# Two attention softmaxes left undivided, shares applied to the sums, one score shift after the other

## The chip, the cores and the metric

The program runs on all 8 cores of one Trainium2 chip. Each core takes 4 of the 32 images and the whole of the weights; the cores don't talk to each other. The metric is the device time of the slowest core in microseconds, the median of several executions.

## The reference, cut to what matters

A small vision transformer: patch embedding, attention, expert layer, attention, quantised gated layer. The change is in the two attentions, each with 12 heads of 16 and 36 tokens per image.

```python
# attention 0
qkv = (x @ w_qkv).reshape(B, N, 3, H, hd)
attn = jnp.einsum('bhqd,bhkd->bhqk', q, k) * scale
attn = attn + jnp.einsum('bhqd,qkd->bhqk', q, emb_k) * scale
attn = jax.nn.softmax(attn, axis=-1)
out = jnp.einsum('bhqk,bhkd->bhqd', attn, v)
out = out + jnp.einsum('bhqk,qkd->bhqd', attn, emb_v)
return out.transpose(0, 2, 1, 3).reshape(B, N, C) @ w_proj + b_proj

# attention 1 (rotary q and k, causal, one sink per head)
att = jnp.where(causal[None, None], att, -jnp.inf)
att = jnp.concatenate([sink_col, att], axis=-1)
att = jax.nn.softmax(att, axis=-1)[..., 1:]
y = jnp.einsum('bhqk,bhkd->bhqd', att, v)
y = (y.transpose(0, 2, 1, 3).reshape(B, T, C) @ W_proj + b_proj) * rezero
```

## The kernel before

A core's 4 images are worked as two pairs (p = 0, 1) of 72 tokens, each pair with four PSUM banks of its own (0 to 3, 4 to 7). For a pair, TensorE (PE) makes the scores of all heads, VectorE (DVE) takes the row maximum and subtracts it, ScalarE (ACT) takes the exponential, DVE sums the rows, inverts the sums and multiplies the probabilities by them; PE transposes the probabilities, they are copied out of PSUM, and PE makes the weighted sums with the values. DVE does all this for pair 0 and then for pair 1, and PE follows. In attention 0 the sums of both pairs then go through 13 products by position class (`by_classes`), and the result OT0 through the output projection; in attention 1 the sums go straight to the projection. Each engine runs its own list of instructions in order and waits on semaphores; GpSimd (POOL) rounds the weights of the last layer beside attention 1 and then adds the bias to h2, which `attended_again` waits for. `stay_warm` issues 128x512 bf16 products of zeros whose results nobody reads.

Of the kernel before, what the change touches and what calls it, by code (L numbers as in the profile page):

```python
# [177 lines left out]
class Attention:  # L178
# [7 lines left out]
    def __init__(self, nc, tag, sem, sb, ps, ident, QT, KT, va, UT, start, sinks=None):  # L186
        self.nc, self.ps, self.ident, self.QT, self.KT, self.va, self.UT = nc, ps, ident, QT, KT, va, UT
        self.start, self.sinks = start, sinks
        self.probs = [sb(f"{tag}_probs{p}", [128, HEADS * QW]) for p in range(GROUPS)]
        self.pt = [sb(f"{tag}_probs_by_key{p}", [128, HEADS // 2, 128]) for p in range(GROUPS)]  # L190
        self.top, self.den = sb(f"{tag}_row_max", [128, GROUPS, HEADS]), sb(f"{tag}_row_sum", [128, GROUPS, HEADS])
        self.sink_part = sb(f"{tag}_sink_part", [128, GROUPS, HEADS])
        self.cleared, self.scored, self.shifted = sem(f"{tag}_cleared"), sem(f"{tag}_scored"), sem(f"{tag}_shifted")
        self.steps, self.exp_ready = sem(f"{tag}_softmax_steps"), sem(f"{tag}_exp")
        self.sink_exp, self.probs_ready = sem(f"{tag}_sink_exp"), sem(f"{tag}_probs")
        self.turned, self.turned_copied = sem(f"{tag}_turned"), sem(f"{tag}_turned_copied")
        self.summed, self.sums_copied = sem(f"{tag}_summed"), sem(f"{tag}_sums_copied")
        self.n = 0
# [21 lines left out]
    def turn(self, pe, p):  # L220
        pe.wait_ge(self.probs_ready, p + 1)
        for n in range(HEADS // 2):
            pair = self.probs[p][:, n * 128:(n + 1) * 128]
            out = self.ps[:, self.BANK[p] + n // 4, n % 4 * 128:(n % 4 + 1) * 128]
            last = self.nc.tensor.transpose(out, pair, self.ident[:, :])  # L225
            if n == 3:
                last.then_inc(self.turned, 1)
        last.then_inc(self.turned, 1)
# [3 lines left out]

    def weighted_sums(self, pe, p):
        pe.wait_ge(self.turned_copied, 2 * p + 2)
        for g in range(HG):
            for bb in range(PER):
                for j in range(4):
                    row, jj, quad = QW * (j % 2), j // 2, HP * out_quadrant(j)
                    at = g * GT + bb * TOK
                    out = self.ps[quad:quad + HP, self.BANK[p] + 2 + j % 2, at:at + TOK]  # L240
                    last = self.nc.tensor.matmul(out, self.va[row:row + TOK, p * PER + bb, 2 * g + jj, :],
                                                 self.pt[p][row:row + TOK, 2 * g + jj, QW * bb:QW * bb + TOK],
                                                 start=True, stop=True)
        last.then_inc(self.summed, 1)
# [37 lines left out]
    def normalise(self, dve, p):  # L282
        nc, den = self.nc, self.den[:, p, :]
        dve.wait_ge(self.exp_ready, p + 1)
        nc.vector.reduce_sum(self.by_head(den), self.probs_of(p), AX.X).then_inc(self.steps, 1)  # L285
        self.n += 1
        dve.wait_ge(self.steps, self.n)
        if self.sinks is not None:
            dve.wait_ge(self.sink_exp, p + 1)
            nc.vector.tensor_tensor(den, den, self.sink_part[:, p, :], ALU.add).then_inc(self.steps, 1)  # L290
            self.n += 1
            dve.wait_ge(self.steps, self.n)
        nc.vector.reciprocal(den, den).then_inc(self.steps, 1)
        self.n += 1
        dve.wait_ge(self.steps, self.n)
        dve.wait_ge(self.cleared, GROUPS)
        nc.vector.tensor_tensor(self.probs_of(p), self.probs_of(p), spread(self.by_head(den), 3, TOK),  # L297
                                ALU.mult).then_inc(self.probs_ready, 1)

    def copy_turned(self, eng, copy, p, half):  # L300
        eng.wait_ge(self.turned, 2 * p + half + 1)
        first, last = 4 * half, (4, HEADS // 2)[half]
        copy(self.pt[p][:, first:last, :].rearrange("k n q -> k (n q)"),  # L303
             self.ps[:, self.BANK[p] + half, 0:(last - first) * 128]).then_inc(self.turned_copied, 1)

    def copy_sums(self, eng, copy, p, half):
        eng.wait_ge(self.summed, p + 1)
        rows = slice(64 * half, 64 * (half + 1))
        copy(self.UT[rows, :, group(p)], self.ps[rows, self.BANK[p] + 2 + half, 0:HG * GT].rearrange(
            "f (g q) -> f g q", g=HG)).then_inc(self.sums_copied, 1)  # L310

    def vector(self, dve, values_copied, sums_alone=False):
        copy = self.nc.vector.tensor_copy
        self.shift(dve, 0)
        self.normalise(dve, 0)

        dve.wait_ge(values_copied, 1)
        self.shift(dve, 1)
        self.normalise(dve, 1)
        self.copy_sums(dve, copy, 0, 1)  # L320
        self.copy_turned(dve, copy, 1, 1)
        if not sums_alone:
            self.copy_sums(dve, copy, 1, 1)

    def scalar(self, act, copy_values, meanwhile=None, sums_alone=False):

        copy = self.nc.scalar.copy
        self.scalar_exp(act, 0)
        copy_values()
        self.copy_turned(act, copy, 0, 0)  # L330
        self.copy_turned(act, copy, 0, 1)
        self.scalar_exp(act, 1)
        if meanwhile is not None:
            meanwhile()
        self.copy_sums(act, copy, 0, 0)
        self.copy_turned(act, copy, 1, 0)
        self.copy_sums(act, copy, 1, 0)
        if sums_alone:
            self.copy_sums(act, copy, 1, 1)

    def await_sums(self, eng, p):
        eng.wait_ge(self.sums_copied, 2 * p + 2)
# [26 lines left out]
def program(nc, ins, shapes, ins_types, out):  # L369
    with ExitStack() as ctx:  # L370
# [85 lines left out]
        for pack in EARLY_PACKS:  # L456
# [43 lines left out]
                          (held["identb"][:, :], held["mask1"][:, :]), held["sinks"])  # L500
# [88 lines left out]
        VBANK, VCOL = Attention.BANK[1] + 3, 512 - IMAGES * EC  # L589
# [4 lines left out]
        with nc.Block() as block:  # L594
# [29 lines left out]
            def _(pe):  # L624
# [16 lines left out]
                for p in range(GROUPS):  # L641
                    norm0.tensor(pe, p)
                await_pack(pe, "qkv0")
# [10 lines left out]
                def values(xnT, w, done):  # L654

                    for b in range(IMAGES):
# [18 lines left out]
                stay_warm(3, 7)  # L675
# [3 lines left out]
                values(xnT0, held["wv0"], v0_done)  # L679
                attn0.scores(pe, 1)  # L680
                pe.wait_ge(attn0.shifted, 1)
                stay_warm(2, attn0.BANK[0] + 3)
                for p in range(GROUPS):
                    attn0.turn(pe, p)
                    stay_warm(2, attn0.sums_bank(p))
                    pe.wait_ge(v0_ready, 1)
                    pe.wait_ge(tables_spread, ROWS_SPREAD)
                    attn0.weighted_sums(pe, p)
                    stay_warm((4, 2)[p], (0, 5)[p])
# [4 lines left out]
                by_classes(value_classes, UT0[:, :, :].rearrange("p g t -> p (g t)"), 0, o0_classed)  # L694

# [6 lines left out]
                stay_warm(2, 5)  # L702
                pe.wait_ge(o0_ready, 2)
                for p in range(GROUPS):
                    project_out(p, held["wp0"], OT0, out0_done)
# [150 lines left out]
                stay_warm(3, 7)  # L856
# [3 lines left out]
                values(xnT2, held["wv1"], v1_done)  # L860
                attn1.scores(pe, 1)
                pe.wait_ge(attn1.shifted, 1)
                stay_warm(5, attn1.BANK[0] + 3)
                attn1.turn(pe, 0)
                stay_warm(2, attn1.sums_bank(0))
                pe.wait_ge(v1_ready, 1)
                attn1.weighted_sums(pe, 0)
                stay_warm(4, 0)
                attn1.turn(pe, 1)
                attn1.await_sums(pe, 0)  # L870
                project_out(0, held["wp1"], UT1, out1_done)
                attn1.weighted_sums(pe, 1)
                stay_warm(2, 5)
                attn1.await_sums(pe, 1)
                project_out(1, held["wp1"], UT1, out1_done)
# [17 lines left out]
                stay_warm(20, 3)  # L893
# [13 lines left out]
            def _(act):  # L907
# [16 lines left out]
                def copy_values(attn, va, done, ready):  # L924
                    act.wait_ge(done, 1)
                    act.wait_ge(attn.scored, 2)
# [3 lines left out]
                def values0():  # L930
                    copy_values(attn0, va0, v0_done, v0_ready)
# [3 lines left out]
                act.wait_ge(o0_classed, 1)  # L935
                nc.scalar.copy(OT0[0:64, :, :].rearrange("f g t -> f (g t)"), head_columns(0)[0:64, :]).then_inc(o0_ready, 1)
# [61 lines left out]
                attn1.scalar(act, lambda: copy_values(attn1, va1, v1_done, v1_ready), sums_alone=True)  # L998
# [40 lines left out]
            def _(dve):  # L1039
# [5 lines left out]
                def embedded(p):  # L1045
# [14 lines left out]
                attn0.vector(dve, v0_ready)  # L1060
                dve.wait_ge(o0_classed, 1)
                nc.vector.tensor_copy(OT0[64:128, :, :].rearrange("f g t -> f (g t)"), head_columns(0)[64:128, :]).then_inc(
                    o0_ready, 1)
# [127 lines left out]
                attn1.vector(dve, v1_ready, sums_alone=True)  # L1191
# [348 lines left out]
```

## Time and profile before

| what | value |
|---|---|
| median of 3 runs (lowest, highest) | 119.97 us (119.94, 120.54) |
| the profiled execution: time, span of its slowest core | 119.79 us, 118.0 us |
| spans of the 8 cores | 116.9 to 118.0 us |
| granted TensorE clock, mean by core | 0.985 to 0.996 |
| busy share of the span: PE, DVE, ACT, POOL | 83%, 58%, 48%, 29% |
| attention 0: 21.0 to 36.7 us; PE, DVE, ACT busy | 13.40, 7.68, 6.07 us |
| attention 1: 86.0 to 103.0 us; PE, DVE, ACT, POOL busy | 14.00, 11.64, 8.20, 12.61 us |
| L570 (`stay_warm`) in all | x112, 29.7 us |
| chain that ended last, by engine | PE 53%, DVE 22%, ACT 12%, DMA 6%, issue 4% |

Times of the profile are microseconds from the first instruction of the slowest core; the span leaves out what the device time has around the program. A busy PE includes the products of zeros. The chain is followed back from the last instruction, at each step to what released it.

### The profile page before, as it was taken

Reading aid. Unit: us, or ns where it says so; the run is one execution under the profiler, and the core shown is the slowest. Engines: PE = TensorE matmul, PEld = TensorE weight load, DVE = VectorE, ACT = ScalarE, POOL = GpSimd, SP = SyncE. Lnnn points to the kernel's source line nnn. Section 1 sums busy time; section 2 is a strip of 40 time slices with the busy share of each in tenths; the row PEclk is TensorE's granted clock in tenths of the full one; section 3 lists DMA queues with packets and bytes.
Section 4 is the critical chain, followed back from the end, with each engine's and each line's share of the span. In section 5 each row is a group of like instructions: output and inputs, shape, how many; then the busy total and the mean of one; then the engine's idle time right before and its main releaser. Section 6 shows DMA issues by size and latency. Waiting matters only on the chain.

```text
span 118.0 us, 3369 instructions; the slowest of 8 cores (116.9 to 118.0 us)
## 1 busy us (share of the span) xinstructions
PE 98.4 (83%) x1455; PEld 66.5 (56%) x1469; DVE 68.8 (58%) x176; ACT 56.7 (48%) x106; POOL 34.3 (29%) x52
## 2 busy tenths in 40 slices
PE   6819699987799999889999799977999668999931
PEld 1507299754496465567866556643957246544321
DVE  5002602476403719899974978747227975776981
ACT  5000510635306238978747999264063234758620
POOL 8501388000000006605000000003999995003000
PEclk9999999999999999999999999999999999999997
DMA  3998153637336293760000000000000000000001
GB/s 71 217 253 314 40 186 103 258 108 253 111 94 267 67 387 160 266 254 6 0 6 6 3 0 6 0 0 0 8 0 6 0 0 6 0 0 3 0 0 38
DMA packets 2487, 10.31 MB, mean 87 GB/s; under 512 B 536, under 2 KB 1064, under 8 KB 1832
## 3 DMA queue, kind: packets, MB, share of 16 engines
q1 hardware_dynamic: 2472, 10.09, 25.6%
q8 instruction: 11, 0.18, 0.6%
q14 instruction: 4, 0.03, 0.1%
HBM read 9.98 MB, written 0.11 MB: 86 GB/s over the span
## 4 chain that ended last, share of the span: by engine, by line
PE 53%; DVE 22%; ACT 12%; DMA 6%; issue 4%; SPq 1%; DVEq 0%
PE banks L740 8%; PE banks L570 6%; DMA x_and_tok_w<-in_emb_dram 6%; PE banks L788 6%; PE banks L667 6%; PE banks L698 4%; ACT hidden L967 3%; PE banks L650 3%; PE banks L850 3%; PE banks L225 3%; PE banks L752 3%; DVE a_probs L297 2%; DVE a_row_sum L285 2%; ACT a_probs L276 2%; PE banks L633 2%
## 5 line engine op out<-in xcount | busy, mean ns | idle before, releaser
L570 PE MATMUL banks<-zeros 128*128 128x512 bf16 x112 | 29.7, 390 | 3.2 <-issue 1.6
L1117 DVE TENSOR_TENSOR hidden<-hidden,weights_by_expert 128x864 f32<-128x864 f32 (+1 forms) x22 | 21.4, 1029 | 3.8 <-ACT hidden L967 3.7
L967 ACT ACTIVATE hidden<-banks 128x864 f32<-128x864 f32 (+1 forms) x22 | 18.0, 865 | 4.2 <-PE banks L740 4.0
L570 PEld LDWEIGHTS banks<-zeros 128*128 128x128 bf16 x126 | 11.3, 100 | 12.8 <-issue 1.5
L740 PE MATMUL banks<-z_by_head,w_by_row 17*128 17x144 f32 x256 | 11.2, 300 | 1.4 <-ACT hidden L967 1.4
L1329 POOL TENSOR_SCALAR pack_ffn_f<-pack_ffn_f,w_inverse 128x192 f32<-128x192 f32 (+1 forms) x6 | 4.2, 720 | 26.7 <-DVE ln_xn L113 26.7
L579 ACT ACT_TABLE_LOAD x9 | 11.5, 1283 | 0.9 <-PEq L1525 0.7
L740 PEld LDWEIGHTS banks<-z_by_head,w_by_row 17*128 17x128 f32 x256 | 8.6, 184 | 4.6 <-ACT hidden L967 3.8
L788 PE MATMUL banks<-hidden,pack_w_f 128*16 128x144 f32 x256 | 9.9, 288 | 0.0
L1311 POOL TENSOR_TENSOR expert_exp<-expert_scores,best 128x320 f32<-128x320 f32 x2 | 1.5, 730 | 25.0 <-ACT expert_scores L947 24.8
L788 PEld LDWEIGHTS banks<-hidden,pack_w_f 128*16 128x16 f32 x256 | 6.3, 96 | 2.7 <-issue 1.3
L141 ACT ACTIVATE ln_rstd<-ln_mean_var,pack_first_f 72x1 f32<-72x1 f32 x6 | 1.8, 294 | 12.6 <-DVE ln_mean_var L107 12.6
L633 PE MATMUL banks<-x_and_tok_w 128*72 128x192 f32 x24 | 4.9, 351 | 3.0 <-DMA x_and_tok_w<-in_emb_dram 3.0
L633 PEld LDWEIGHTS banks<-x_and_tok_w 128*72 128x72 f32 x24 | 3.6, 157 | 4.7 <-DMA x_and_tok_w<-in_emb_dram 4.3
L303 ACT COPY a_probs_by_key<-banks 128x512 f32<-128x512 f32 (+1 forms) x6 | 2.9, 516 | 6.4 <-PE banks L225 6.4
L1338 POOL TENSOR_SCALAR w_in_rounded<-pack_ffn_f 96x1024 bf16<-96x1024 f32 x2 | 5.5, 2767 | 0.1
L1047 DVE TENSOR_TENSOR h<-banks,pack_first_f 72x192 f32<-72x192 f32 x2 | 0.7, 338 | 8.3 <-PE banks L633 8.3
L225 PE MATMUL banks<-pack_first_f,a_probs 128*128 128x128 f32 x24 | 3.5, 282 | 2.3 <-DVE a_probs L297 2.3
L225 PEld LDWEIGHTS banks<-pack_first_f,a_probs 128*128 128x128 f32 x24 | 2.6, 140 | 4.2 <-DVE a_probs L297 4.2
L259 DVE TENSOR_REDUCE a_row_max<-banks 128x12 f32<-128x432 f32 x4 | 2.4, 605 | 2.8 <-PE banks L214 2.8
L285 DVE TENSOR_REDUCE a_row_sum<-a_probs 128x12 f32<-128x432 f32 x4 | 2.4, 603 | 2.6 <-ACT a_probs L276 2.6
L850 PE MATMUL banks<-xnT_and_ones,pack_attention_f 97*128 97x144 f32 x24 | 3.2, 289 | 0.9 <-DVE xnT_and_ones L170 0.9
(177 smaller groups left out, 171.1 us busy)
## 6 DMA issues: line engine op xcount, KB each, us to landing
w_by_row<-in_w_dram SPq DMA_DIRECT2D x2, 1024.0 KB, 6.0
pack_ffn_f<-in_pack_ffn_f_dram SPq DMA_DIRECT2D x1, 1760.0 KB, 7.7
pack_attention_f<-in_pack_attention_f_dram SPq DMA_DIRECT2D x1, 1452.5 KB, 6.3
pack_w_f<-in_pack_w_f_dram SPq DMA_DIRECT2D x1, 1024.0 KB, 6.4
pack_qkv_f<-in_pack_qkv_f_dram SPq DMA_DIRECT2D x1, 594.0 KB, 8.3
pack_sums_f<-in_pack_sums_f_dram SPq DMA_DIRECT2D x1, 592.0 KB, 9.7
pack_choice_f<-in_pack_choice_f_dram SPq DMA_DIRECT2D x1, 512.0 KB, 3.6
x_and_tok_w<-in_emb_dram SPq DMA_DIRECT2D x1, 504.0 KB, 7.3
```

The costliest lines, as they stand in the source:

```text
L225: last = self.nc.tensor.transpose(out, pair, self.ident[:, :])
L285: nc.vector.reduce_sum(self.by_head(den), self.probs_of(p), AX.X).then_inc(self.steps, 1)
L570: nc.tensor.matmul(ps[:, bank, :], zeros[:, 0:128], zeros[:, :], start=True, stop=True)
L579: nc.scalar.activation(act_junk[0:1, column:column + 1], zeros[0:1, 0:1], function)
L633: last = nc.tensor.matmul(ps[0:GT, p, 0:E], emb[:, k, group(p)], emb[:, k, NT:NT + E], start=k == 0, stop=k == PK - 1)
L667: last = nc.tensor.matmul(to, matrices[:, n, :], cols, start=n == 0, stop=n == CLASSES - 1, skip_group_check=True)
L740: last = nc.tensor.matmul(ps[:, bank, at:at + NT], w1[rows, h, c * 128:(c + 1) * 128], zq[rows, h, 0:NT], start=True, stop=True)
L788: last = nc.tensor.matmul(ps[QUAD * j:QUAD * j + R_, 7, h * NT:(h + 1) * NT], held["W2"][:, u * R_:(u + 1) * R_], hidden[:, at:at + NT], s ...
L850: last = nc.tensor.matmul(ps[:, bank, g * NT:(g + 1) * NT], held[w][:, a, g, :], xnT2[:, a, 0:NT], start=a == 0, stop=a == 1)
L967: nc.scalar.activation(hidden[:, at:at + width].rearrange("p (b n) -> p b n", b=banks), ps[:, bank:bank + banks, 0:run], ACT.Gelu_apprx_ta ...
L1117: nc.vector.tensor_tensor(own, own, weights, ALU.mult).then_inc(mult_done, 1)
L1338: last = nc.gpsimd.tensor_scalar(w_q[k][:, a, :], w[:, a, :], ROUND, None, ALU.subtract)
```

## The change

The probabilities stay undivided: PE transposes the exponentials as soon as ACT has made them. The inverted row sums are turned and spread over the rows of the sums by 12 PE products a pair (`spread_shares`), copied to SBUF by ACT, and DVE multiplies by them: in attention 0 when it evicts OT0 (two products of DVE where DVE and ACT copied one half each), in attention 1 when it evicts the weighted sums. DVE shifts the scores of both pairs before it does anything else; ACT takes both exponentials first. The values product is split in two halves around the scores, its PSUM bank is 3 in place of 7, and the products of zeros have other counts, places and banks.

```diff
     def turn(self, pe, p):
-        pe.wait_ge(self.probs_ready, p + 1)
+        pe.wait_ge(self.cleared, GROUPS)
+        pe.wait_ge(self.exp_ready, p + 1)
...
+    def sums_at(self, p, half):
+
+        return self.BANK[p] + 2 + (0 if self.scaled_sums else half)
+
+    SHARE_COL = 256
+
+    def spread_shares(self, pe, p):
+
+        pe.wait_ge(self.turned_copied[p], 2)
+        pe.wait_ge(self.inverted, p + 1)
+        own = self.ident[:, :].rearrange("q (b t) -> q b t", b=PER)[:, :, 0:TOK]
+        for g in range(HG):
+            at = self.SHARE_COL + g * GT
+            for j in range(4):
+                quad, head = HP * out_quadrant(j), j * HG + g
+                out = self.ps[quad:quad + HP, self.BANK[p] + 1, at:at + GT].rearrange("f (b t) -> f b t", b=PER)
+                last = self.nc.tensor.matmul(out, self.den[:, p, head:head + 1].to_broadcast([128, HP]), own, start=True,
+                                             stop=True)
+        last.then_inc(self.spread_out, 1)
+
+    def copy_shares(self, act, p):
+        act.wait_ge(self.spread_out, p + 1)
+        self.nc.scalar.copy(self.shares[:, :, group(p)], self.ps[
+            :, self.BANK[p] + 1, self.SHARE_COL:self.SHARE_COL + HG * GT].rearrange("f (g q) -> f g q", g=HG)).then_inc(
+                self.spread_copied, 1)
...
     def weighted_sums(self, pe, p):
-        pe.wait_ge(self.turned_copied, 2 * p + 2)
+        pe.wait_ge(self.turned_copied[p], 2)
...
-    def normalise(self, dve, p):
+    def invert_sums(self, dve, p):
         nc, den = self.nc, self.den[:, p, :]
         dve.wait_ge(self.exp_ready, p + 1)
         nc.vector.reduce_sum(self.by_head(den), self.probs_of(p), AX.X).then_inc(self.steps, 1)
@@ -290,56 +322,58 @@
             nc.vector.tensor_tensor(den, den, self.sink_part[:, p, :], ALU.add).then_inc(self.steps, 1)
             self.n += 1
             dve.wait_ge(self.steps, self.n)
-        nc.vector.reciprocal(den, den).then_inc(self.steps, 1)
-        self.n += 1
-        dve.wait_ge(self.steps, self.n)
-        dve.wait_ge(self.cleared, GROUPS)
-        nc.vector.tensor_tensor(self.probs_of(p), self.probs_of(p), spread(self.by_head(den), 3, TOK),
-                                ALU.mult).then_inc(self.probs_ready, 1)
+        nc.vector.reciprocal(den, den).then_inc(self.inverted, 1)
...
-    def vector(self, dve, values_copied, sums_alone=False):
+        copy(self.UT[rows, :, group(p)], self.ps[rows, self.sums_at(p, half), 0:HG * GT].rearrange(
+            "f (g q) -> f g q", g=HG)).then_inc(self.sums_copied[p], 1)
+
+    def scale_sums(self, dve, p):
+
+        dve.wait_ge(self.summed, p + 1)
+        dve.wait_ge(self.spread_copied, p + 1)
+        self.nc.vector.tensor_tensor(self.UT[:, :, group(p)], self.ps[:, self.sums_at(p, 0), 0:HG * GT].rearrange(
+            "f (g q) -> f g q", g=HG), self.shares[:, :, group(p)], ALU.mult).then_inc(self.sums_copied[p], 2)
+
+    def vector(self, dve):
         copy = self.nc.vector.tensor_copy
         self.shift(dve, 0)
-        self.normalise(dve, 0)
-
-        dve.wait_ge(values_copied, 1)
         self.shift(dve, 1)
-        self.normalise(dve, 1)
-        self.copy_sums(dve, copy, 0, 1)
+        self.copy_turned(dve, copy, 0, 1)
+        self.invert_sums(dve, 0)
         self.copy_turned(dve, copy, 1, 1)
-        if not sums_alone:
+        self.invert_sums(dve, 1)
+        if self.scaled_sums:
+            self.scale_sums(dve, 0)
+            self.scale_sums(dve, 1)
+        else:
             self.copy_sums(dve, copy, 1, 1)
 
-    def scalar(self, act, copy_values, meanwhile=None, sums_alone=False):
+    def scalar(self, act, copy_values):
 
         copy = self.nc.scalar.copy
         self.scalar_exp(act, 0)
+        self.scalar_exp(act, 1)
         copy_values()
         self.copy_turned(act, copy, 0, 0)
-        self.copy_turned(act, copy, 0, 1)
-        self.scalar_exp(act, 1)
-        if meanwhile is not None:
-            meanwhile()
-        self.copy_sums(act, copy, 0, 0)
         self.copy_turned(act, copy, 1, 0)
-        self.copy_sums(act, copy, 1, 0)
-        if sums_alone:
-            self.copy_sums(act, copy, 1, 1)
+        if not self.scaled_sums:
+            self.copy_sums(act, copy, 0, 0)
+            self.copy_sums(act, copy, 0, 1)
+            self.copy_sums(act, copy, 1, 0)
+        self.copy_shares(act, 0)
+        self.copy_shares(act, 1)
...
-        VBANK, VCOL = Attention.BANK[1] + 3, 512 - IMAGES * EC
+        VBANK, VCOL = Attention.BANK[0] + 3, 512 - IMAGES * EC
...
+                    stay_warm(1, 7)
...
-                def values(xnT, w, done):
-
-                    for b in range(IMAGES):
+                def values(xnT, w, half, done):
+
+                    for b in range(half * PER, (half + 1) * PER):
...
                 by_classes(key_classes, base[:, :], 6, q0_classed)
-                stay_warm(3, 7)
+                values(xnT0, held["wv0"], 0, v0_done)
                 pe.wait_ge(k0_ready, 1)
                 pe.wait_ge(q0_ready, 2)
                 attn0.scores(pe, 0)
-                values(xnT0, held["wv0"], v0_done)
+                stay_warm(1, 7)
                 attn0.scores(pe, 1)
                 pe.wait_ge(attn0.shifted, 1)
-                stay_warm(2, attn0.BANK[0] + 3)
-                for p in range(GROUPS):
-                    attn0.turn(pe, p)
-                    stay_warm(2, attn0.sums_bank(p))
-                    pe.wait_ge(v0_ready, 1)
-                    pe.wait_ge(tables_spread, ROWS_SPREAD)
-                    attn0.weighted_sums(pe, p)
-                    stay_warm((4, 2)[p], (0, 5)[p])
+                values(xnT0, held["wv0"], 1, v0_done)
+                attn0.turn(pe, 0)
+                stay_warm(1, attn0.BANK[0] + 2)
+                attn0.turn(pe, 1)
+                pe.wait_ge(v0_ready, 1)
+                pe.wait_ge(tables_spread, ROWS_SPREAD)
+                attn0.weighted_sums(pe, 0)
+                attn0.weighted_sums(pe, 1)
+                attn0.spread_shares(pe, 0)
+                stay_warm(1, attn0.BANK[1])
                 await_pack(pe, "sums0")
                 for p in range(GROUPS):
                     attn0.await_sums(pe, p)
                 pe.wait_ge(tables_spread, ALL_SPREAD)
                 by_classes(value_classes, UT0[:, :, :].rearrange("p g t -> p (g t)"), 0, o0_classed)
+                attn0.spread_shares(pe, 1)
 
                 def project_out(p, w, src, done):
                     for g in range(HG):
@@ -699,9 +737,9 @@
                                                 stop=g == HG - 1)
                     last.then_inc(done, 1)
 
-                stay_warm(2, 5)
-                pe.wait_ge(o0_ready, 2)
-                for p in range(GROUPS):
+                stay_warm(2, 7)
+                for p in range(GROUPS):
+                    pe.wait_ge(o0_ready, p + 1)
                     project_out(p, held["wp0"], OT0, out0_done)
...
-                stay_warm(3, 7)
+                values(xnT2, held["wv1"], 0, v1_done)
                 pe.wait_ge(q1_ready, 1)
                 pe.wait_ge(k1_ready, 1)
                 attn1.scores(pe, 0)
-                values(xnT2, held["wv1"], v1_done)
+                stay_warm(3, 7)
                 attn1.scores(pe, 1)
                 pe.wait_ge(attn1.shifted, 1)
-                stay_warm(5, attn1.BANK[0] + 3)
+                values(xnT2, held["wv1"], 1, v1_done)
+                stay_warm(2, attn1.BANK[0] + 2)
                 attn1.turn(pe, 0)
-                stay_warm(2, attn1.sums_bank(0))
+                stay_warm(3, attn1.BANK[0] + 2)
+                attn1.turn(pe, 1)
+                stay_warm(1, attn1.sums_bank(1))
                 pe.wait_ge(v1_ready, 1)
                 attn1.weighted_sums(pe, 0)
-                stay_warm(4, 0)
-                attn1.turn(pe, 1)
-                attn1.await_sums(pe, 0)
-                project_out(0, held["wp1"], UT1, out1_done)
+                attn1.spread_shares(pe, 0)
                 attn1.weighted_sums(pe, 1)
-                stay_warm(2, 5)
-                attn1.await_sums(pe, 1)
-                project_out(1, held["wp1"], UT1, out1_done)
+                attn1.spread_shares(pe, 1)
+                stay_warm(2, attn1.BANK[1])
+                for p in range(GROUPS):
+                    attn1.await_sums(pe, p)
+                    project_out(p, held["wp1"], UT1, out1_done)
...
-                stay_warm(20, 3)
+                stay_warm(24, 3)
...
-                def copy_values(attn, va, done, ready):
-                    act.wait_ge(done, 1)
-                    act.wait_ge(attn.scored, 2)
+                def copy_values(va, done, ready):
+                    act.wait_ge(done, 2)
                     nc.scalar.copy(va[:, :, :, 0:HD], ps[:, VBANK, VCOL:VCOL + IMAGES * EC].rearrange(
                         "k (b h d) -> k b h d", b=IMAGES, d=HD)).then_inc(ready, 1)
 
                 def values0():
-                    copy_values(attn0, va0, v0_done, v0_ready)
+                    copy_values(va0, v0_done, v0_ready)
 
                 attn0.scalar(act, values0)
 
-                act.wait_ge(o0_classed, 1)
-                nc.scalar.copy(OT0[0:64, :, :].rearrange("f g t -> f (g t)"), head_columns(0)[0:64, :]).then_inc(o0_ready, 1)
                 preload(ACT.Sqrt, 7)
...
-                attn1.scalar(act, lambda: copy_values(attn1, va1, v1_done, v1_ready), sums_alone=True)
+                attn1.scalar(act, lambda: copy_values(va1, v1_done, v1_ready))
...
-                attn0.vector(dve, v0_ready)
+                attn0.vector(dve)
                 dve.wait_ge(o0_classed, 1)
-                nc.vector.tensor_copy(OT0[64:128, :, :].rearrange("f g t -> f (g t)"), head_columns(0)[64:128, :]).then_inc(
-                    o0_ready, 1)
+                for p in range(GROUPS):
+                    dve.wait_ge(attn0.spread_copied, p + 1)
+                    nc.vector.tensor_tensor(OT0[:, :, group(p)], head_columns(0).rearrange("f (g t) -> f g t", g=HG)[
+                        :, :, group(p)], attn0.shares[:, :, group(p)], ALU.mult).then_inc(o0_ready, 1)
...
-                attn1.vector(dve, v1_ready, sums_alone=True)
+                attn1.vector(dve)
```

## Rows read from the trace of the kernel before

**Rows 1.** Timeline, attention 0: start us, busy us, engine, line, operation.

```profile
23.36 0.61 DVE L266 TENSOR_TENSOR a_probs<-banks,a_row_max 128x432 f32<-128x432 f32 x1
24.01 0.56 ACT L276 ACTIVATE a_probs<-a_probs 128x432 f32<-128x432 f32 x1 [1.19 <-DVE a_probs L266]
...
25.54 0.48 ACT L927 COPY va<-banks 128x384 f32<-128x384 f32 x1 [0.98 <-PE banks L214]
...
30.46 0.59 ACT L303 COPY a_probs_by_key<-banks 128x512 f32<-128x512 f32 x1 [1.61 <-PE banks L225]
...
31.25 0.62 PE L241 MATMUL banks<-a_probs_by_key,va 36*32 36x36 f32 x48 [0.18 <-DVE a_probs_by_key L303]
...
32.56 3.42 PE L667 MATMUL banks<-UT,value_classes 128*128 128x60 f32 x26
```

**Rows 2.** Timeline, attention 1: POOL's bias sum, DVE's second residual sum.

```profile
98.07 0.99 POOL L1293 TENSOR_TENSOR h_and_bias<-h,bp_times_rezero 72x384 f32<-72x384 f32 x1
...
101.44 0.41 DVE L1178 SCALAR_TENSOR_TENSOR h<-banks,pack_attention_f,h_and_bias 72x192 f32<-72x192 f32 x1 [0.50 <-PE banks L698]
```

More of the change, by code:

```diff
@@ L184, with __init__ @@
     BANK = (0, 4)
-    def __init__(self, nc, tag, sem, sb, ps, ident, QT, KT, va, UT, start, sinks=None):
+    def __init__(self, nc, tag, sem, sb, ps, ident, QT, KT, va, UT, start, sinks=None,
+                 scaled_sums=False):
         self.nc, self.ps, self.ident, self.QT, self.KT, self.va, self.UT = nc, ps, ident, QT, KT, va, UT
-        self.start, self.sinks = start, sinks
+        self.start, self.sinks, self.scaled_sums = start, sinks, scaled_sums
         self.probs = [sb(f"{tag}_probs{p}", [128, HEADS * QW]) for p in range(GROUPS)]
@@ L192, in __init__ @@
         self.sink_part = sb(f"{tag}_sink_part", [128, GROUPS, HEADS])
+        self.shares = sb(f"{tag}_shares_by_row", [128, HG, NT])
+        self.inverted, self.spread_out, self.spread_copied = (sem(f"{tag}_{n}") for n in (
+            "sums_inverted", "shares_spread", "shares_copied"))
         self.cleared, self.scored, self.shifted = sem(f"{tag}_cleared"), sem(f"{tag}_scored"), sem(f"{tag}_shifted")
         self.steps, self.exp_ready = sem(f"{tag}_softmax_steps"), sem(f"{tag}_exp")
-        self.sink_exp, self.probs_ready = sem(f"{tag}_sink_exp"), sem(f"{tag}_probs")
-        self.turned, self.turned_copied = sem(f"{tag}_turned"), sem(f"{tag}_turned_copied")
-        self.summed, self.sums_copied = sem(f"{tag}_summed"), sem(f"{tag}_sums_copied")
+        self.sink_exp = sem(f"{tag}_sink_exp")
+        self.turned, self.summed = sem(f"{tag}_turned"), sem(f"{tag}_summed")
+        self.turned_copied, self.sums_copied = ([sem(f"{tag}_{n}{p}") for p in range(GROUPS)] for n in (
+            "turned_copied", "sums_copied"))
         self.n = 0
@@ L239, in weighted_sums @@
                     at = g * GT + bb * TOK
-                    out = self.ps[quad:quad + HP, self.BANK[p] + 2 + j % 2, at:at + TOK]
+                    out = self.ps[quad:quad + HP, self.sums_at(p, j % 2), at:at + TOK]
                     last = self.nc.tensor.matmul(out, self.va[row:row + TOK, p * PER + bb, 2 * g + jj, :],
@@ L303, in copy_turned @@
         copy(self.pt[p][:, first:last, :].rearrange("k n q -> k (n q)"),
-             self.ps[:, self.BANK[p] + half, 0:(last - first) * 128]).then_inc(self.turned_copied, 1)
+             self.ps[:, self.BANK[p] + half, 0:(last - first) * 128]).then_inc(self.turned_copied[p], 1)
     def copy_sums(self, eng, copy, p, half):
@@ L308, in copy_sums @@
         rows = slice(64 * half, 64 * (half + 1))
-        copy(self.UT[rows, :, group(p)], self.ps[rows, self.BANK[p] + 2 + half, 0:HG * GT].rearrange(
-            "f (g q) -> f g q", g=HG)).then_inc(self.sums_copied, 1)
-    def vector(self, dve, values_copied, sums_alone=False):
+        copy(self.UT[rows, :, group(p)], self.ps[rows, self.sums_at(p, half), 0:HG * GT].rearrange(
[5 more added lines that the diff above has]
+            "f (g q) -> f g q", g=HG), self.shares[:, :, group(p)], ALU.mult).then_inc(self.sums_copied[p], 2)
@@ L341, in await_sums @@
     def await_sums(self, eng, p):
-        eng.wait_ge(self.sums_copied, 2 * p + 2)
+        eng.wait_ge(self.sums_copied[p], 2)
 def free_size(shape):
@@ L499, in program @@
         attn1 = Attention(nc, "a1", sem, late, ps, ident, QT1, KT1, va1, UT1,
-                          (held["identb"][:, :], held["mask1"][:, :]), held["sinks"])
+                          (held["identb"][:, :], held["mask1"][:, :]), held["sinks"], True)
         hiding = ExitStack()
```

## The prediction, made before the changed kernel ran

> In attention 0 the time is set by DVE, ACT and PE taking turns on one pair after the other: max, shift, exponential, row sum, reciprocal, multiply, transpose, copy, weighted sums, and only then the class products, which start at 32.56 us [rows 1]. The change takes row sum, reciprocal and multiply off that path and lets the two pairs overlap.
>
> New order, from the rows: the shift of pair 0 ends at 23.97 as before; scores of pair 1 are ready by then, so its max and shift end 1.3 us later, near 25.3, and its exponential (0.56) near 25.9. ACT then copies the values (0.48) and the two halves of the transposes (0.59 each), which ends near 27.7. Both weighted sums (0.62 each, the first already under way) end near 28.4 and the sums are evicted by 29.0; DVE's two row sums fit beside this. The shares of pair 0 are spread before that. So the class products start near 29.2, 3.3 us earlier. They cost the same 3.42 us [rows 1]. Behind them the shares of pair 1, their copy and two multiplies on one engine, where two engines copied one half each, cost about 0.4 us more. Attention 0: 2.9 us less.
>
> In attention 1 the weighted sums come about as much earlier, but `attended_again` also waits for h2 with its bias, and POOL, busy without a gap with the weights, has it only at 99.06 [rows 2]. The first residual sum stays there; with 1.85 us of DVE work for pair 0, the second starts near 100.95 instead of 101.44 [rows 2]. Attention 1: 0.5 us less. The four more dummies in the last layer fit into PE's wait.
>
> Sum: 119.97 - 2.9 - 0.5 = 116.6 us.
>
> The strongest way to the other side: with fewer dummies PE idles in the new waits and its clock falls to half for the class products and the projection; 3.42 and 2.2 us then take twice as long, 5.6 us more, and the time is near 122.2 us.
>
> I predict 116.7 us, range 115.9 to 118.2; faster by over 0.5% with 0.92, within 0.5% with 0.03, slower with 0.05.

## The result, and the profile after

| what | before | changed |
|---|---|---|
| median before; ratio of the changed kernel to it, where no core's clock fell for long | 119.97 us | 0.9718 (0.9678 to 0.9759), so 116.6 us |
| spans of cores whose clock stayed up until the last layer | 116.9 to 118.0 us | 111.7 to 112.1 us |
| mean clock by core in the recorded execution | 0.985 to 0.996 | 0.942 to 1.000 |
| start of the key class products to start of the value class products | 14.95 us | 11.11 us |
| the same on the two cores on which PE stopped on the way | it stopped on none | 13.30 and 11.63 us |

By the ratio the change is faster by 2.8%, and the predicted 116.7 us is met within 0.1 us. The ratio leaves executions out in which a core's clock fell to half for long, and these were more with the changed kernel: 14 of its 20 executions took 119.1 to 123.4 us and 6 took 115.9 to 117.1, where before 16 of 20 took 119.2 to 121.2 and 4 over 124, so that the medians of all 20, 120.72 and 120.57 us, show nothing of the gain.

The cores of one recorded execution of the changed kernel, with span and mean granted TensorE clock:

```profile
core: us from the first to the last instruction, mean granted TensorE clock
...
core 1: 113.5 us, clock 0.985
core 2: 118.7 us, clock 0.942
...
core 6: 111.7 us, clock 0.992
core 7: 112.1 us, clock 1.000
```

Core 6 shows the change with the clock up (before, the same core took 116.9 us). Its timeline of attention 0, which answers to [rows 1]:

```profile
21.99 0.61 DVE L298 TENSOR_TENSOR a_probs<-banks,a_row_max 128x432 f32<-128x432 f32 x1
...
23.15 0.61 DVE L298 TENSOR_TENSOR a_probs<-banks,a_row_max 128x432 f32<-128x432 f32 x1
...
23.79 0.56 ACT L308 ACTIVATE a_probs<-a_probs 128x432 f32<-128x432 f32 x1 [0.59 <-DVE a_probs L298]
...
24.26 0.46 ACT L966 COPY va<-banks 128x384 f32<-128x384 f32 x1
...
24.62 1.13 ACT L330 COPY a_probs_by_key<-banks 128x512 f32<-128x512 f32 x2
...
25.35 1.24 PE L273 MATMUL banks<-a_probs_by_key,va 36*32 36x36 f32 x96
...
25.82 0.59 DVE L317 TENSOR_REDUCE a_row_sum<-a_probs 128x12 f32<-128x432 f32 x1
...
26.52 0.58 PE L255 MATMUL banks<-pack_first_f,a_row_sum 128*32 128x72 f32 x24
...
27.34 3.42 PE L702 MATMUL banks<-UT,value_classes 128*128 128x60 f32 x26 [0.24 <-DVE UT L336]
...
31.65 2.11 PE L736 MATMUL banks<-pack_sums_f,OT 128*72 128x192 f32 x12
```

The second shift ends 1.16 us behind the first, the weighted sums of both pairs run in one block of 1.24 us, and DVE's row sums lie beside ACT's copies instead of ahead of them. The value class products start 11.11 us after the key class products (27.34 against 16.23) where it was 14.95. Behind them little changes: from their start to the second residual sum it was 6.33 us and is 6.46.

The same core in attention 1, which answers to [rows 2]:

```profile
92.58 0.99 POOL L1332 TENSOR_TENSOR h_and_bias<-h,bp_times_rezero 72x384 f32<-72x384 f32 x1
...
93.61 0.41 DVE L1217 SCALAR_TENSOR_TENSOR h<-banks,pack_attention_f,h_and_bias 72x192 f32<-72x192 f32 x1 [1.35 <-POOL h_and_bias L1332]
93.67 4.05 PE L604 MATMUL banks<-zeros 128*128 128x512 bf16 x18
...
95.38 0.40 DVE L1217 SCALAR_TENSOR_TENSOR h<-banks,pack_attention_f,h_and_bias 72x192 f32<-72x192 f32 x1
...
98.59 0.28 PE L922 MATMUL banks<-pack_choice_b,x_quantised 72*96 72x72 bf16 x2 [0.88 <-DVE x_quantised L1254]
```

DVE waits 1.35 us for POOL's bias sum; both residual sums follow it, 1.77 us apart (before 2.36, when the second one waited for PE). Ahead of the transposes at 98.59 PE now idles 0.88 us.

The step of POOL on the small weights, core 6 before (two lines, with DVE's division of the probabilities beside it) and changed (the last line):

```profile
90.55 2.04 POOL L1329 TENSOR_SCALAR pack_ffn_f<-pack_ffn_f,w_inverse 128x192 f32<-128x192 f32 x4
...
91.29 0.61 DVE L297 TENSOR_TENSOR a_probs<-a_probs,a_row_sum 128x432 f32<-128x432 f32 x1
```

```profile
86.55 1.63 POOL L1368 TENSOR_SCALAR pack_ffn_f<-pack_ffn_f,w_inverse 128x192 f32<-128x192 f32 x4
```

Core 2, the slowest of that execution, first its timeline, then its busy time by stretch:

```profile
26.39 0.32 PE L255 MATMUL banks<-pack_first_f,a_row_sum 128*32 128x72 f32 x5
...
28.14 0.93 PE L255 MATMUL banks<-pack_first_f,a_row_sum 128*32 128x72 f32 x19 [1.43 <-issue]
...
29.40 5.56 PE L702 MATMUL banks<-UT,value_classes 128*128 128x60 f32 x26
...
36.60 2.83 PE L736 MATMUL banks<-pack_sums_f,OT 128*72 128x192 f32 x12
```

```profile
core 2: us, PE busy (x) PEld busy (x) DVE busy (x) ACT busy (x) POOL busy (x), PEclk, DMA share, GB/s
24.00:26.00 2.00, 1.99 (x78) 1.43 (x80) 1.67 (x5) 1.74 (x5) 0.00 (x0) 1.00 0.84 348
26.00:28.00 2.00, 0.70 (x53) 0.49 (x44) 0.89 (x3) 0.88 (x3) 0.00 (x0) 0.95 0.29 68
28.00:30.00 2.00, 1.86 (x24) 1.57 (x23) 0.00 (x0) 0.34 (x1) 0.00 (x0) 0.50 0.30 104
30.00:32.00 2.00, 2.00 (x11) 2.00 (x11) 0.00 (x0) 0.00 (x0) 0.00 (x0) 0.50 0.80 266
```

After the fifth of 24 records of the spread products PE stops for 1.43 us, with nothing in its timeline that it waits for, and every other engine runs dry behind it (0.70 us of PE in the stretch 26 to 28). Then the granted clock is 0.50, its lower level of 1.2 GHz, and the class products take 5.56 us instead of 3.42. Core 3 stopped at the same instruction for 0.29 us and kept its clock there.

The trace shows what PE stopped for. It lists a queue of its own for instructions, which moves blocks of 16 KB. First the only queue that moved anything on core 2 from 22 to 25.7 us, then the instruction queue from 25.7 to 26.8 us (packets, MB, share of the DMA engines' time):

```profile
q1 hardware_dynamic: 134, 1.05, 86.7%
```

```profile
q8 instruction: 1, 0.02, 5.6%
```

A load of 1 MB holds the DMA engines from 22.4 to 26.0 us, and only at 25.75, 9.65 us after the start of the key class products, does the block of instructions start to move; it has landed at 26.73, and PE goes on at 28.14. On the six cores that did not stop the block started 6.7 to 7.2 us after the key class products.

### The profile page after: what moved, and what is told of

It is laid out like the page before. It is cut to its first block, busy times and chain, and to the rows that moved or that the text cites. A ratio compares the mean times of both kernels' runs of the same rounds, so it can differ in the third digit from the quotient of the medians.

```text
span 118.7 us, 3553 instructions; the slowest of 8 cores (111.7 to 118.7 us)
## 1 busy us (share of the span) xinstructions
PE 106.0 (89%) x1554; PEld 72.6 (61%) x1554; DVE 66.2 (56%) x175; ACT 56.3 (47%) x105; POOL 34.4 (29%) x52
## 4 chain that ended last, share of the span: by engine, by line
PE 60%; DVE 15%; POOL 14%; ACT 5%; issue 4%; DVEq 0%; POOLq 0%
PE banks L604 12%; PE banks L778 8%; PE banks L702 7%; PE banks L826 6%; PE banks L667 5%; POOL w_in_rounded L1377 5%; POOL pack_ffn_f L1368 3%; ACT hidden L1004 3%; POOL pack_ffn_f L1373 3%; PE banks L685 3%; PE banks L790 3%; POOL w_out_rounded L1377 2%; PE banks L736 2%; PE banks L930 2%; PE banks L255 2%
## 5 line engine op out<-in xcount | busy, mean ns | idle before, releaser
L604 PE MATMUL banks<-zeros 128*128 128x512 bf16 x115 | 31.8, 408 | 1.2 <-DVE zeros L1077 1.2
L604 PEld LDWEIGHTS banks<-zeros 128*128 128x128 bf16 x115 | 10.8, 103 | 13.4 <-issue 3.4
L261 ACT COPY a_shares_by_row<-banks 128x216 f32<-128x216 f32 x4 | 1.4, 340 | 10.3 <-PE banks L255 10.3
L667 PE MATMUL banks<-x_and_tok_w 128*72 128x192 f32 x24 | 6.2, 430 | 0.0
L702 PEld LDWEIGHTS banks<-UT,value_classes 128*128 128x128 f32 x26 | 5.8, 332 | 0.1
L667 PEld LDWEIGHTS banks<-x_and_tok_w 128*72 128x72 f32 x24 | 4.2, 189 | 2.6 <-DMA x_and_tok_w<-in_emb_dram 1.8
L1101 DVE TENSOR_TENSOR OT<-banks,a_shares_by_row 128x216 f32<-128x216 f32 x2 | 0.8, 382 | 8.9 <-PE banks L702 8.0
L702 PE MATMUL banks<-UT,value_classes 128*128 128x60 f32 (+2 forms) x26 | 5.6, 402 | 0.0
L255 PE MATMUL banks<-pack_first_f,a_row_sum 128*32 128x72 f32 x96 | 3.4, 273 | 1.4 <-issue 1.4
L308 ACT ACTIVATE a_probs<-a_probs 128x432 f32<-128x432 f32 x4 | 2.3, 564 | 4.5 <-DVE a_probs L298 4.5
```

Source lines behind the costliest of these rows:

```text
L255: last = self.nc.tensor.matmul(out, self.den[:, p, head:head + 1].to_broadcast([128, HP]), own, start=True, stop=True)
L604: nc.tensor.matmul(ps[:, bank, :], zeros[:, 0:128], zeros[:, :], start=True, stop=True)
L667: last = nc.tensor.matmul(ps[0:GT, p, 0:E], emb[:, k, group(p)], emb[:, k, NT:NT + E], start=k == 0, stop=k == PK - 1)
L702: last = nc.tensor.matmul(to, matrices[:, n, :], cols, start=n == 0, stop=n == CLASSES - 1, skip_group_check=True)
```

## The experiments

Each stands against the kernel before, measured on the same chip; unless said otherwise, times between events are from cores whose clock stayed up on the way. In the expectations and below, the interval is that from the start of the key class products to the start of the value class products. order_filled and loads_held were made after the results of the other four. Each diff is cut to the lines that matter.

### order_alone: division put back, both shifts still first

```diff
 def turn(self, pe, p):
-    pe.wait_ge(self.cleared, GROUPS)
-    pe.wait_ge(self.exp_ready, p + 1)
+    pe.wait_ge(self.probs_ready, p + 1)
...
     nc.vector.reciprocal(den, den).then_inc(self.inverted, 1)
+    dve.wait_ge(self.inverted, p + 1)
+    dve.wait_ge(self.cleared, GROUPS)
+    nc.vector.tensor_tensor(self.probs_of(p), self.probs_of(p), spread(self.by_head(den), 3, TOK),
+                            ALU.mult).then_inc(self.probs_ready, 1)
...
-    attn0.spread_shares(pe, 0)
...
-    attn0.spread_shares(pe, 1)
...
-    attn1.spread_shares(pe, 0)
...
-    attn1.spread_shares(pe, 1)
```

DVE and ACT copy the sums and OT0 again where the changed kernel scales them; the split values product and the counts of products of zeros stay as in the changed kernel.

> The changed kernel with the division put back: both shifts and both exponentials first, then DVE sums, inverts and multiplies the probabilities of pair 0 and pair 1 ahead of the transposes; no shares are spread. On an undisturbed core the interval from the start of the key class products to the start of the value class products was 14.8 us before and is 11.0 us changed. Theory A (letting pair 1 run ahead is about half of the gain, the division on the way to the transposes the other half, and neither is worth its part without the other): 12.9 us, the second residual sum of attention 1 about 2.4 us earlier than before against 4.7 us changed; ratio to the kernel before about 0.985. Theory B (the division ahead of the transposes is what cost the time): little is gained, interval 14.0 us or more, ratio 0.995 to 1.00. Theory C (the order alone did it): 11.0 to 11.5 us, ratio 0.972.

Measured: 123.96 us, ratio 1.027 (1.016 to 1.038, from two of six executions), so not faster; but on core 3, whose clock stayed up, the interval is 13.19 us and the second residual sum of attention 1 lies 81.77 us behind the key class products (83.86 before, 79.15 changed): 2.1 us earlier. Mean clocks went down to 0.916. Core 1 by stretch (length, then PE, PEld, DVE, ACT, POOL busy, granted clock, DMA share, GB/s):

```profile
24.00:26.00 2.00, 0.36 (x6) 0.17 (x3) 1.93 (x5) 0.93 (x2) 0.00 (x0) 1.00 0.81 324
26.00:28.00 2.00, 1.67 (x12) 1.29 (x12) 1.13 (x3) 0.86 (x2) 0.00 (x0) 0.91 0.42 176
28.00:30.00 2.00, 2.00 (x99) 1.59 (x98) 0.42 (x1) 1.14 (x3) 0.00 (x0) 0.50 0.18 32
```

PE was busy for 0.36 of 2 us while DVE divided, and then ran at 0.50. The interval is near the 12.9 us expected, the time isn't near 0.985: the gain and the fallen clock are mixed, so the order was tried again with PE's waits filled.

### order_filled: the same with PE kept busy

```diff
+    stay_warm(6, attn0.BANK[0] + 2)
     attn0.turn(pe, 0)
-    stay_warm(1, attn0.BANK[0] + 2)
+    stay_warm(2, attn0.BANK[0] + 2)
...
-    stay_warm(1, attn0.BANK[1])
+    stay_warm(2, attn0.BANK[1])
...
-    stay_warm(2, attn1.BANK[0] + 2)
+    stay_warm(9, attn1.BANK[0] + 2)
...
-    stay_warm(18, 7)
+    stay_warm(22, 7)
```

> The kernel with the order alone (division put back) again, with PE's new waits filled: 6 products of zeros ahead of the first transposes of attention 0, one more ahead of the second, one more ahead of the class products, 7 more ahead of the first transposes of attention 1, 4 more behind its projections. Theory A (the order alone is worth about 2.1 us on an undisturbed core, and was slower, 1.027, only because PE idled 1.6 us in each attention and its clock fell to half behind that): clocks of 0.98 and more on all cores, interval of 13.2 us, second residual sum 2 us earlier than before, ratio 0.98 to 0.985. Rival (the order alone is no gain): ratio 1.00 or above with the clocks up.

Measured: 117.70 us, ratio 0.979 (0.966 to 0.993, from four executions). All cores' clocks stood at 0.996 and more in the recorded execution, spans 114.5 to 115.5 us, interval 13.2 us on seven cores (13.34 on one), second residual sum 2.06 us earlier. Core 6 by stretch, the same columns:

```profile
24.00:26.00 2.00, 2.00 (x21) 0.94 (x16) 1.90 (x5) 1.17 (x3) 0.00 (x0) 1.00 0.40 78
26.00:28.00 2.00, 1.65 (x12) 1.12 (x12) 1.56 (x4) 0.86 (x2) 0.00 (x0) 1.00 0.98 397
28.00:30.00 2.00, 2.00 (x104) 1.46 (x101) 0.68 (x2) 1.38 (x4) 0.00 (x0) 1.00 0.14 57
```

The order alone is worth about 2.1 us, and only with PE's waits filled: 19 more products of zeros moved the ratio from 1.027 to 0.979. The 2.1 us include what the split of the values product gives: it brings the scores of pair 1 forward, from 2.38 us behind those of pair 0 (core 6 before) to 1.09 us (core 6 changed), ahead of the second shift. What it is worth alone was not run.

### undivided_alone: order of the pairs put back, no division

```diff
         self.shift(dve, 0)
-        self.shift(dve, 1)
         self.copy_turned(dve, copy, 0, 1)
         self.invert_sums(dve, 0)
+        self.shift(dve, 1)
...
         self.scalar_exp(act, 0)
-        self.scalar_exp(act, 1)
         copy_values()
         self.copy_turned(act, copy, 0, 0)
+        self.scalar_exp(act, 1)
```

> The changed kernel with the order of the pairs put back: DVE and ACT finish pair 0 (shift, exponential, copies, row sums) before they shift and exponentiate pair 1; the probabilities stay undivided. Theory A: the second shift waits for the row sums of pair 0, so the interval between the two class products is about 14.0 us and attention 1 ends no earlier than before; in all 0 to 1 us gained, ratio 0.995 to 1.00. Theory B (the division ahead of the transposes cost the time): two multiplies of 0.61 us and more in each attention fall away, the interval is 12 to 12.5 us, ratio 0.98. Theory C (order alone): ratio 1.00 or above.

Measured: 130.53 us, every execution with low clocks (0.932 to 0.957 by core in the recorded one), so no ratio is given. No core kept its clock up from the key class products to the value class products. The shortest interval is that of core 4, 14.41 us, 0.54 us shorter than before; on core 0 it is 14.44. But on both the clock fell at 30 us: on core 0 the spread products took 0.94 us instead of 0.58 just ahead of the value class products. From DVE's last copy of the sums, which ended at 30.56, it would be near 14.0 us with the clock up, an estimate with the 0.25 us that lie between that copy and the products in the changed kernel. In attention 1 four cores (2, 5, 6, 7) kept their clock, and there the way from the residual sum of attention 0 to that of attention 1 took 64.2 us on cores 2 and 5 (62.57 before, 61.58 changed). Core 0:

```profile
22.59 0.61 DVE L298 TENSOR_TENSOR a_probs<-banks,a_row_max 128x432 f32<-128x432 f32 x1
...
25.02 0.42 DVE L330 COPY a_probs_by_key<-banks 128x256 f32<-128x256 f32 x1 [1.83 <-PE banks L231]
25.36 0.59 DVE L317 TENSOR_REDUCE a_row_sum<-a_probs 128x12 f32<-128x432 f32 x1
...
26.71 0.61 DVE L298 TENSOR_TENSOR a_probs<-banks,a_row_max 128x432 f32<-128x432 f32 x1
27.36 0.56 ACT L308 ACTIVATE a_probs<-a_probs 128x432 f32<-128x432 f32 x1 [1.97 <-DVE a_probs L298]
...
28.06 0.84 PE L231 MATMUL banks<-pack_first_f,a_probs 128*128 128x128 f32 x6 [2.86 <-ACT a_probs L308]
```

The second shift stands behind the copy and the row sum of pair 0 and ends at 27.32 us, 4.1 us behind the first one (1.16 us in the changed kernel), and PE idles 2.86 us for it. In attention 1 (core 2) it ends 5.1 us behind the first one, and PE idles 3.03 us. Theory B falls. Theory A holds in kind: its 14.0 us fit the estimate, but it had no loss in attention 1, where 1.6 us were lost. Part of the loss is this kernel's own order: DVE idles 1.83 us (2.14 in attention 1) for PE's transposes ahead of its copy, which stands before the second shift; before, ACT made both copies of pair 0. Undivided probabilities with the copies left to ACT were not run.

### bias_first: POOL adds the bias before it rounds the weights

```diff
                 pool.wait_ge(norm2.normed, GROUPS)
+                pool.wait_ge(scaled_bias_ready, 1)
+                add_bias(hb2, h2, h2_ready, scaled_bias[:, :], hb2_ready)
                 for k, w in enumerate((held["w_in"], held["w_out"])):
...
-                pool.wait_ge(scaled_bias_ready, 1)
-                add_bias(hb2, h2, h2_ready, scaled_bias[:, :], hb2_ready)
                 pool.wait_ge(y_ready, 1)
```

> The changed kernel with one order changed on POOL: the bias is added to h2 before the weights of the last layer are rounded, not after. Theory A (in attention 1 POOL's bias sum now ends last and caps the gain): the first residual sum no longer waits 1.3 us for POOL but starts with the first projection, near 0.75 us earlier, and so does the second; ratio about 0.6% under that of the changed kernel (0.972), 0.966. Rival (the projections or DVE end last there): no difference, 0.972.

Measured: 116.33 us median of all, ratio 0.946 (0.937 to 0.955). The ratio is from two executions of 114.0 and 114.1 us; the other two took 118.6 and 119.3 us, with a core at a mean clock of 0.956 and 0.946. Its timeline on core 0:

```profile
91.17 2.65 POOL L1379 TENSOR_SCALAR w_out_rounded<-pack_ffn_f 128x192 bf16<-128x192 f32 x4
91.27 2.11 PE L736 MATMUL banks<-pack_attention_f,UT 128*72 128x192 f32 x12
...
92.53 0.41 DVE L1217 SCALAR_TENSOR_TENSOR h<-banks,pack_attention_f,h_and_bias 72x192 f32<-72x192 f32 x1 [0.72 <-PE banks L736]
...
94.30 0.40 DVE L1217 SCALAR_TENSOR_TENSOR h<-banks,pack_attention_f,h_and_bias 72x192 f32<-72x192 f32 x1
```

The first residual sum now waits 0.72 us for PE, not for POOL. The way from residual sum to residual sum is 60.2 us, 1.36 us less than in the changed kernel, twice what was expected. POOL's cap is shown. The step from 0.972 to 0.946 is worth some 3.1 us, of which this is less than half. The rest fits the clock, though nothing isolates it: in the recorded execution PE idles 0.25 us ahead of the transposes on all eight cores (0.84 to 0.89 us in the changed kernel), no core's clock falls before 109 us, all eight are at 0.991 or more in the mean, and the spans are 110.7 to 112.2 us.

### dummies22: PE's new idle time in attention 1 filled

```diff
-                stay_warm(18, 7)
+                stay_warm(22, 7)
```

> The changed kernel with 22 products of zeros in place of 18 between the output projection of attention 1 and the transposes of the quantised activations, so that the 0.84 us in which PE idles there are filled. Theory A (this new idle time lets the clock fall to half at the up projection in three to four of eight cores): no core falls there, and the slowest core of a fast execution gains 0.5 to 1.5 us; ratio 0.960 to 0.967. Rival (the falls there have nothing to do with it): as many cores fall there, ratio 0.972.

Measured: 118.81 us median, one of four executions at 115.4 us. In the changed kernel four of eight cores lost the clock behind this idle time. Core 1 by stretch of 1 us, same columns:

```profile
98.00:99.00 1.00, 0.29 (x2) 0.00 (x0) 0.93 (x6) 0.76 (x2) 0.00 (x0) 1.00 0.00 0
99.00:100.00 1.00, 0.34 (x3) 0.22 (x4) 0.93 (x5) 0.28 (x1) 0.00 (x0) 1.00 0.00 0
100.00:101.00 1.00, 1.00 (x7) 0.59 (x8) 0.02 (x1) 0.58 (x2) 0.00 (x0) 1.00 0.00 0
101.00:102.00 1.00, 1.00 (x5) 0.41 (x4) 0.54 (x1) 0.63 (x2) 0.00 (x0) 0.60 0.00 0
102.00:103.00 1.00, 1.00 (x4) 0.38 (x3) 0.52 (x2) 0.98 (x2) 0.71 (x1) 0.50 0.00 0
```

PE was busy 0.29 and 0.34 us in two of them, and from the end of the up projection on the clock was 0.50. From the second residual sum to the end this core took 17.6 us, core 7 with its clock up 16.4. With 22 products of zeros, core 0:

```profile
94.56 4.91 PE L604 MATMUL banks<-zeros 128*128 128x512 bf16 x22
...
99.45 0.28 PE L922 MATMUL banks<-pack_choice_b,x_quantised 72*96 72x72 bf16 x2
```

PE's products end with the wait, and on none of the eight cores does the clock fall there. In the kernel with the loads held (below), which has the 18 products and the idle time again, it fell there on two. Other falls stayed (two cores in attention 0, one in the expert layer), so what this filling is worth in time is open.

### loads_held: no data in flight in attention 0

```diff
+                sp.wait_ge(attn0.summed, GROUPS)
                 load_w1(sp, 0)
                 sp.wait_ge(loaded_w1[0], 16)
```

> The changed kernel with the expert layer's loads held back: SP waits for both weighted sums of attention 0 before it issues the first half of the layer's first weights, so no data transfer is in flight between about 17 and 26.5 us. In the changed kernel's trace, PE stops for up to 1.4 us after the fifth of the first spread products, for nothing that the profile shows, always at the same instruction and not on every core, and where it stops the clock can fall to half during the class products (118.7 us against 112 us). Theory A (PE's next block of instructions is fetched late because it shares the DMA engines with the data): no core stops there, the interval between the class products is 11.1 us on all eight cores, no clock falls behind it; the median of all executions comes down to near 117 us; ratio of the comparison 0.965 to 0.972. Rival (the fetch is late by itself, since PE gets there sooner): two to four of eight cores still stop 0.3 to 1.5 us, and nothing changes.

Measured: all eight cores kept an interval of 11.11 to 11.27 us, none stopped over 0.25 us in attention 0, no clock fell there. The block of instructions started 6.8 to 7.1 us after the key class products on every core. But the median was 119.86 us: four cores now stopped in the expert layer, 0.7 to 2.2 us, where the held transfers had moved to. Core 0:

```profile
58.92 0.66 PE L827 MATMUL banks<-hidden,pack_w_f 128*16 128x144 f32 x11
...
61.82 0.68 PE L827 MATMUL banks<-hidden,pack_w_f 128*16 128x144 f32 x13 [2.24 <-issue]
```

The stops went where the data went; none of the three kernels with the loads in their old place (changed, bias_first, dummies22) stopped in the expert layer for longer than 0.3 us. The instruction queue agrees in all four. On the four cores of the three kernels with stops of 1.03 to 1.50 us apart from core 2 above, a load of 1 MB had begun at 22.1 to 23.1 us and the block started only as it ended, 9.0 to 9.9 us after the key class products; for the two stops of 0.29 and 0.34 us it started at 8.2 us in one case and took 2.7 us, where most take about 1, in the other. In all eleven stops of 0.29 us and more at these two places the block landed late and PE went on 1.3 to 1.6 us after it had landed; here on core 0 it landed at 60.22. The queue names no engine: that the block is PE's is read from these eleven stops. So the first theory's cause holds, though not its time. Each kernel has one recorded execution.

## Why the prediction was right, and where its steps were off

- **The bound.** It said that before, DVE, ACT and PE took turns on one pair after the other, in attention 0 up to the class products. Right: with both shifts and exponentials first and the probabilities undivided, the value class products start 11.11 us after the key class products instead of 14.95. This is the main cause of the outcome. With the order alone, division kept, it was 13.2 us; with the undivided probabilities alone, in the old order of pairs, 14.4 us with the clock already down in the last microsecond, near 14.0 by estimate with the clock up.
- **Neither half does it alone.** The new order with the division kept gave 0.979 (0.966 to 0.993) once PE's waits were filled with products of zeros, 2.1 us by the traces; with the waits left open PE idled, the clock fell behind it and the ratio was 1.027. Undivided probabilities in the old order of pairs gained 0.5 us in attention 0 (near 1 by estimate with the clock up) and lost 1.6 us in attention 1, where DVE also idled 2.14 us ahead of a copy that ACT made before. Together the two gain 4.7 us on a core whose clock stays up: 3.7 in attention 0, 1.0 in attention 1. The prediction took both as one and did not split them. Both of these kernels kept the split values product, which has the scores of pair 1 ready 1.29 us sooner behind those of pair 0; its own share was not tested.
- **Attention 0, the term of 2.9 us was too small.** It expected the class products 3.3 us earlier and 0.4 us lost behind them. Measured: 3.84 us earlier and 0.13 us lost. ACT's values copy and two pieces of transposes took 1.49 us end to end where 1.66 and gaps were charged, and the spread of pair 1's shares lay beside DVE's first multiply.
- **Attention 1, the term of 0.5 us was half of it.** The mechanism was right: it said that the first residual sum would stay where POOL's bias sum ends, and this sum now waits 1.35 us for it. With the bias added before the weights are rounded, the second residual sum of attention 1 followed that of attention 0 1.36 us sooner, and the ratio, from two executions, was 0.946 (0.937 to 0.955). But from POOL's start to the first residual sum behind it was 0.38 us less (17.44 to 17.06 us), where the prediction let it stay: POOL's step on the small weights took 1.63 us where it took 2.03 with DVE's division beside it. And the second residual sum followed 1.77 us behind the first instead of 2.36; 1.85 was charged.
- **A missed term: the clock gave some back.** The two terms sum to 3.4 us and the ratio is worth 3.4 us, but through two errors that cancel, so the hit within 0.1 us is luck. A core whose clock stayed up gained 5.2 us (116.9 to 111.7 on core 6: 4.7 in the attentions, the rest in the first load and the last layer). In each of the seven executions that the ratio rests on, the slowest core spanned 114.1 to 115.8 us at a mean clock of 0.963 to 0.985, where 111.7 to 112.1 were possible; these have no trace of their own, so that the clock took the 2 to 4 us is read from these means alone.
- **The rival was real, with another trigger.** It said that PE idles in the new waits and the class products and the projection take twice as long at half clock, 5.6 us more, near 122.2 us. On one core of the recorded execution the clock did fall there, but the two took 5.56 and 2.83 us instead of 3.42 and 2.11, 2.9 us more and not 5.6; with the stop ahead of them and the rest at that clock the second residual sum came 5.8 us late, and the span was 118.7 us. And PE didn't idle for want of products of zeros; it stopped 1.43 us inside the spread products for its next block of instructions. That block started 2.5 to 2.9 us later than on the cores without a stop, as a data load of 1 MB ended, and PE went on 1.41 us after it had landed. With the data transfers moved away from attention 0, no core stopped there, and four stopped in the expert layer instead. The Trainium skill, "Runtime: NRT & Kernel Launch", section "Instruction fetch mechanics", says that a sequencer drives its own DMA queue to fetch the next block while it executes the present one. The trace agrees: its instruction queue moves 16 KB at a time while PE works. The Trainium skill's "mostly hidden" doesn't hold here, with stops of 1.43 and 2.24 us measured.
- **Two more places where the clock fell were not foreseen.** PE now finishes attention 1 early, idles 0.84 to 0.89 us ahead of the transposes, and on four of eight cores the clock fell during or behind the up projection; it cost one of them 1.2 us. With four more products of zeros there it fell on none. And on two cores it fell in the expert layer, where nothing was changed, and cost each 1.3 us; why is open.

## What to carry to other kernels

Move a scaling past a transpose or a product only together with the order that lets the next group start: here the order alone gave 2.1 us, the undivided probabilities alone gained at most 1 us in one attention and lost 1.6 us in the other, and both together gave 4.7 us. A wait that is taken off the path uncovers the next: look which other engine (here POOL with a bias sum that could run 16 us earlier) ends last once yours is fast. When a path gets shorter, count PE's idle time again everywhere behind it, also where nothing was edited. And where PE stops with no wait in the profile, look at the instruction queue beside the data queues: a large load just ahead can hold back the next block.

## What the runs showed of the hardware

- PE can stop 0.3 to 2.2 us with no wait that the profile puts down to another engine, at the same instruction on some cores and not on others. In three kernels with the same list of PE's instructions up to there it was always after the fifth of 24 records of the same products. In all eleven such stops a 16 KB block of instructions had landed 1.3 to 1.6 us before PE went on; in the five of 1 us and more in attention 0 the block started only as a 1 MB data load ended, 9.0 to 9.9 us after the key class products and not 6.7 to 7.9 as where PE did not stop. With the loads moved, the stops moved.
- The same stop took the clock down on one core and not on another: after 1.09 us at the same instruction it fell to 1.2 GHz on one (22 products of zeros) and stayed at 1.00 on another (bias added early), and after 1.51 us in the expert layer it stayed at 1.00 too (loads moved). At 1.2 GHz the class products took 2.1 us more than their 3.4.
- POOL's TENSOR_SCALAR on 128x192 (x4) took 2.03 us before, with DVE's multiply of the probabilities (0.61 us) beside it, and 1.63 us without it, in the changed kernel and in that with undivided probabilities in the old order. With the order alone, where the multiplies lay beside POOL's next step of the same shape, that step took 2.26 us instead of 1.58 to 1.62, and the first one 1.63.
